# A chain of eight layers on one core: work of the mixture of experts, of the hashed mixture and of the last attention placed differently

**Trace summary.** How to read it: one execution, slowest core, us unless ns; L and a number is a source line. 1 busy time by engine, 2 the same in 40 slices (tenths; PEclk the granted TensorE clock), 3 DMA queues, 4 the chain that set the end, 5 groups by cost and what they waited for, 6 DMA issues and landing times. The chain is left out here.

```text
span 2017.0 us, 67844 instructions
## 1 busy us (share of the span) xinstructions
PE 1676.7 (83%) x27632; PEld 1293.2 (64%) x27632; DVE 1311.1 (65%) x3420; ACT 1261.4 (63%) x2248; POOL 505.5 (25%) x734
## 2 busy tenths in 40 slices
PE   2999767765577699969997999986779999996898
PEld 2888656663233588856775666653457777775887
DVE  3788467776522567654445787767668888886565
ACT  2899334443222588838995666655657887872898
POOL 1122134444300422217885111111120000003000
PEclk9999768887699799979998999999989999996999
DMA  7000000000000100000000000000020000000000
GB/s 292 16 3 3 1 1 1 2 2 1 1 4 3 64 3 3 3 2 2 1 2 1 2 2 2 2 2 1 1 85 3 3 3 3 3 3 1 13 18 18
DMA packets 10003, 29.11 MB, mean 14 GB/s; under 512 B 2122, under 2 KB 6619, under 8 KB 8548
## 3 DMA queue, kind: packets, MB, share of 16 engines
q1 hardware_dynamic: 9268, 21.95, 2.9%
q10 hardware_dynamic: 432, 2.83, 0.4%
HBM read 22.68 MB, written 2.10 MB: 12 GB/s over the span
## 5 line engine op out<-in xcount | busy, mean ns | idle before, releaser
L354 DVE TENSOR_REDUCE a_mx<-a_s 128x8 f16<-128x1024 f32 x320 | 390.7, 1221 | 147.5 <-PE a_s L676 146.6
L516 ACT ACTIVATE big<-a_s 128x1024 f32<-128x1024 f32 x256 | 262.2, 1024 | 66.9 <-PE a_s L690 66.3
L690 PE MATMUL a_s<-negident,a_mx 128*128 128x128 f16 x2560 | 198.6, 221 | 0.0
L236 POOL COPY a_vx<-a_v 128x128 f32<-128x128 f32 (+1 forms) x128 | 35.4, 277 | 649.2 <-issue 612.4
L690 PEld LDWEIGHTS a_s<-negident,a_mx 128*128 128x128 f16 x2560 | 159.6, 100 | 22.5 <-issue 0.2
L1288 POOL TENSOR_TENSOR m_h_lo<-m_h,m_h_hi 128x512 f16<-128x512 f32 x128 | 145.6, 1158 | 54.4 <-ACT m_h_hi L1276 32.8
L676 PE MATMUL a_s<-a_kst,a_qst 32*128 32x128 f16 x2560 | 128.6, 218 | 26.3 <-ACT big L516 21.9
L704 PE MATMUL a_o<-big,a_vx 128*32 128x128 f32 x4096 | 138.4, 276 | 0.0
L676 PEld LDWEIGHTS a_s<-a_kst,a_qst 32*128 32x128 f16 x2560 | 74.6, 93 | 88.3 <-issue 60.2
L1313 DVE SCALAR_TENSOR_TENSOR x_all<-m_z_ps,m_wgt_s,x_all 128x128 f32<-128x128 f32 x256 | 72.1, 344 | 90.8 <-PE m_z_ps L1244 90.4
L684 PE MATMUL a_s<-a_qst,a_kst 32*128 32x128 f16 x2560 | 127.8, 218 | 0.7 <-DVE a_mx L354 0.6
(11 more groups left out here) (353 smaller groups left out, 5439.8 us busy)
## 6 DMA issues: line engine op xcount, KB each, us to landing
pool<-in_e_w SPq DMA_DIRECT2D x2, 2048.0 KB, 10.0
ctxT<-in_ctxT ACTq DMA_DIRECT2D x1, 2048.0 KB, 9.3
x_all<-in_x SPq DMA_DIRECT2D x4, 512.0 KB, 12.6
pool<-in_m_w SPq DMA_DIRECT2D x2, 1024.0 KB, 5.9
pool<-in_z_wa SPq DMA_DIRECT2D x1, 2048.0 KB, 7.9
pool<-in_z_wb SPq DMA_DIRECT2D x1, 2048.0 KB, 12.4
out<-z_o SPq DMA_DIRECT2D x32, 64.0 KB, 1.5
mats<-in_mats SPq DMA_DIRECT2D x1, 1472.0 KB
```

The source lines that it names most:

```text
L354: dve.tensor_reduce(mx[:, p % 2, :], s_ps[:, pair(p)].rearrange("p i j t -> p (i j) t"), AX.X, ALU.max).then_inc(mx_ready, 1)
L516: act.activation(pr[:, u if NH == 1 else p // 2, pair(p)], s_ps[:, pair(p)], ACT.Exp, scale=scale).then_inc(p_ready, 1)
L690: last = pe.matmul(s_ps[:, i, j, :], mx[:, p % 2, 4 * n + j:4 * n + j + 1].broadcast_to([P, P]), m["negident"][:], start=False, stop=True, ...
```

**Timings so far.**

| | us |
|---|---|
| measured, median of three | 2019.64 |
| the profiled execution, its time | 2018.82 |
| its span | 2017.0 |
| stretch 284 to 486 (experts): TensorE, VectorE, ScalarE, GpSimd busy | 141.25, 140.39, 88.19, 101.15 of 202.00; granted clock 0.88 |
| stretch 1360 to 1480 (hashed): TensorE, VectorE, ScalarE, GpSimd busy | 85.61, 84.16, 69.77, 25.48 of 120.00; granted clock 0.93 |
| stretch 1500 to 1820 (last attention): TensorE, VectorE, ScalarE, GpSimd busy | 299.17, 261.31, 255.05, 27.79 of 320.00; granted clock 1.00 |
| statistics of three groups in a row of the experts start at | 326.23, 352.42, 377.39 |
| the preparation of the next four blocks (ready) of one group on VectorE | 327.65 to 332.57 |
| outputs z_hi and z_lo of one expert on VectorE (128x128) | 0.35 each |
| yb of one block on VectorE, and its addition to x | 0.28, and 0.29 to 0.98 |
| a 128x512 fp16 output in order: ScalarE (xe_hi, L1628), VectorE (xe_lo, L1544) | 0.60, 0.69 |

**Task.**

```python
x = x + L0_xattn(layernorm(x), ctx)             # 16 heads
x = x + L0_ffn(layernorm(x), gate_w, w1, w2)    # expert choice, 8 experts
x = x + L1_xattn(layernorm(x), ctx)             # recurrence
x = x + L1_ffn(layernorm(x))                    # attention, then top-2 of 8 experts
x = x + L2_xattn(layernorm(x), ctx, mask)
x = x + L2_ffn(layernorm(x))                    # shared FFN and hashed experts
x = x + L3_xattn(layernorm(x), ctx)             # differential, 32 half-heads
x = x + L3_ffn(layernorm(x))                    # zones

def L0_ffn(x, gate_w, w1, w2):                  # x is (32, 128, 128), k = 32
    probs = softmax(x @ gate_w).transpose(0, 2, 1)
    g, m = top_k(probs, k)
    h = gelu(x[m] @ w1[e]) @ w2[e]              # 128 to 512 to 128, per expert
    return zeros.at[m].add(g * h).astype(bfloat16)

def L2_ffn(x):                                  # token t goes to experts that a hash of t gives
    shared = silu(x @ sw1 + sb1) * (x @ sw3 + sb3) @ sw2 + sb2
    for k in range(2):
        out += gelu(x[e] @ w1[e] + b1[e]) @ w2[e] + b2[e]
    return (shared + out / 2) / 2

def L3_xattn(q, k, v):                          # a1, a2: softmaxes of two half-heads
    return ((a1 - lam * a2) @ v) * (1 - lam_init) @ out_proj
```

**Change tried.** In the experts' stage z_hi and yb move from VectorE to ScalarE (z_high, y_keep), yb of four blocks is one tile with one output and one addition, and the preparation of the next group's blocks (ready) stands one block at a time between the experts. In the hashed stage TensorE writes the turned tokens to their places by class, so that ScalarE and VectorE read and write in order; the gate and the hashed product of each half k alternate, and the turning back and the addition to x of a group stand in the next group's step. In the last attention a stacking or its copy comes ahead of the values or of the copy of the values' product, in three places.

```diff
@@ -575,10 +575,10 @@
                         exp(b, u, 1)
+                    if there(b, 1):
+                        k_keep(b + 1, v, 1)
                     if there(b, -1):
                         u_keep(b - 1, 1)
-                    if there(b, 1):
-                        k_keep(b + 1, v, 1)
                     if there(b, 0):
@@ -780,9 +780,10 @@
                         turn_back(b - 1, 0)
-                        values(b - 1, v, 1)
                     if there(b, 1):
                         stack(b + 1, v, True, 1)
+                    if there(b, -1):
+                        values(b - 1, v, 1)
                     if there(b, 0):
@@ -797,10 +798,10 @@
                         o_turn(b - 1, v)
+                    if there(b, 2):
+                        stack(b + 2, u, False, 1)
                     if there(b, 0):
                         values(b, u, 0)
-                    if there(b, 2):
-                        stack(b + 2, u, False, 1)
 
@@ -1486,7 +1487,7 @@
         z_hi, z_lo = sb("z_hi", [P, 2, E, D], F16), sb("z_lo", [P, 2, E, D], F16)
-        yb = sb("yb", [P, 2, D], BF16)
+        yb = sb("yb", [P, G, D], BF16)
         g_ps = ctx.enter_context(nc.psum_tensor("e_g_ps", [P, 512], F32))
@@ -1529,15 +1530,15 @@
             def _(dve):
-                def ready(g, u):
-                    wait(dve, gx_done, 2 * (g - 1))
-                    wait(dve, ohw_ready, G * (g - 1))
-                    for i in range(G):
-                        dve.tensor_scalar(xn[:, u, i, :], m["x"][:, G * g + i, :], m["rstd"][:, bass.ds(G * g + i, 1)],
-                                          m["nmr"][:, bass.ds(G * g + i, 1)], ALU.mult, ALU.add).then_inc(xn_ready, 1)
-                        dve.tensor_tensor(oh[:, u, i], m["iota"][:].unsqueeze(1).broadcast_to([P, E, K]),
-                                          rank[:, G * g + i, :].unsqueeze(2).broadcast_to([P, E, K]), ALU.is_equal)\
-                            .then_inc(oh_ready, 1)
+                def ready(g, u, i):
+                    if i == 0:
+                        wait(dve, gx_done, 2 * (g - 1))
+                        wait(dve, ohw_ready, G * (g - 1))
+                    dve.tensor_scalar(xn[:, u, i, :], m["x"][:, G * g + i, :], m["rstd"][:, bass.ds(G * g + i, 1)],
+                                      m["nmr"][:, bass.ds(G * g + i, 1)], ALU.mult, ALU.add).then_inc(xn_ready, 1)
+                    dve.tensor_tensor(oh[:, u, i], m["iota"][:].unsqueeze(1).broadcast_to([P, E, K]),
+                                      rank[:, G * g + i, :].unsqueeze(2).broadcast_to([P, E, K]), ALU.is_equal)\
+                        .then_inc(oh_ready, 1)
 
@@ -1553,35 +1554,25 @@
 
-                def keep_z(g, u, e):
+                def z_low(g, u, e):
                     n = E * g + e
-                    p = prob[:, u, e:e + 1]
-                    dve.wait_ge(z_done, n + 1)
-                    if e == 0:
-                        dve.wait_ge(gw_ready, 2 * (g + 1))
-                        wait(dve, y_done, g - 1)
-                    dve.tensor_scalar(z_hi[:, u, e, :], z_ps[:, 0:D], p, None, ALU.mult).then_inc(zhi_ready, 1)
                     dve.wait_ge(zhi_ready, n + 1)
-                    dve.scalar_tensor_tensor(z_lo[:, u, e, :], z_ps[:, 0:D], p, z_hi[:, u, e, :], ALU.mult, ALU.subtract)\
-                        .then_inc(z_ready, 1)
-
-                def finish(g, i):
-
-                    if i == 0:
-                        dve.wait_ge(y_done, g + 1)
-                    wait(dve, x_done, G * g + i - 1)
-                    dve.tensor_scalar(yb[:, i % 2, :], y_ps[:, i, 0:D], 1.0 / WS, None, ALU.mult).then_inc(y_read, 1)
-                    dve.wait_ge(y_read, G * g + i + 1)
-                    x = m["x"][:, G * g + i, :]
-                    dve.tensor_tensor(x, x, yb[:, i % 2, :], ALU.add).then_inc(x_done, 1)
+                    dve.scalar_tensor_tensor(z_lo[:, u, e, :], z_ps[:, 0:D], prob[:, u, e:e + 1], z_hi[:, u, e, :], ALU.mult,
+                                             ALU.subtract).then_inc(z_ready, 1)
+
+                def finish(g):
+                    dve.wait_ge(y_read, g + 1)
+                    x = m["x"][:, G * g:G * g + G, :]
+                    dve.tensor_tensor(x, x, yb[:], ALU.add).then_inc(x_done, 1)
 
                 def statistics(g):
-                    dve.wait_ge(x_done, G * (g + 1))
+                    dve.wait_ge(x_done, g + 1)
                     for i in range(G):
...
 
-                ready(0, 0)
+                for i in range(G):
+                    ready(0, 0, i)
                 for half in range(2):
@@ -1591,31 +1582,32 @@
                     if before:
-                        keep_z(g - 1, 1 - u, E - 2)
+                        z_low(g - 1, 1 - u, E - 2)
                     if more:
-                        ready(g + 1, 1 - u)
+                        ready(g + 1, 1 - u, 0)
                     if before:
-                        keep_z(g - 1, 1 - u, E - 1)
+                        z_low(g - 1, 1 - u, E - 1)
+                    if more:
+                        ready(g + 1, 1 - u, 1)
                     for e in range(E - 2):
-                        keep_z(g, u, e)
+                        z_low(g, u, e)
+                        if more and e < 2:
+                            ready(g + 1, 1 - u, 2 + e)
                         if more and e in (1, 2):
                             x_low(g + 1, 1 - u, e - 1)
-                        if before and e >= 4:
-                            for i in range(2):
-                                finish(g - 1, 2 * (e - 4) + i)
                         if more and e in (3, 4):
...
                     if before:
+                        finish(g - 1)
                         statistics(g - 1)
...
                 dve.sem_inc(ln_ready, 1)
-                keep_z(NG - 1, 1, E - 2)
-                keep_z(NG - 1, 1, E - 1)
-                for i in range(G):
-                    finish(NG - 1, i)
+                z_low(NG - 1, 1, E - 2)
+                z_low(NG - 1, 1, E - 1)
+                finish(NG - 1)
                 statistics(NG - 1)
@@ -1627,6 +1619,18 @@
                                    g_ps[:].rearrange("p (i e k) -> p e i k", i=2, e=E), ACT.Copy).then_inc(xhi_ready, 1)
+
+                def z_high(g, u, e):
+                    act.wait_ge(z_done, E * g + e + 1)
+                    if e == 0:
+                        act.wait_ge(gw_ready, 2 * (g + 1))
+                        wait(act, y_done, g - 1)
+                    act.activation(z_hi[:, u, e, :], z_ps[:, 0:D], ACT.Copy, scale=prob[:, u, e:e + 1]).then_inc(zhi_ready, 1)
+
+                def y_keep(g):
+                    act.wait_ge(y_done, g + 1)
+                    wait(act, x_done, g)
+                    act.activation(yb[:], y_ps[:, :, 0:D], ACT.Copy, scale=1.0 / WS).then_inc(y_read, 1)
 
@@ -1637,13 +1641,22 @@
                         act.activation(h[:, e % 2], h_ps[:, e % 2], ACT.Gelu_apprx_tanh, scale=1.0 / WS).then_inc(h_ready, 1)
+                        if e >= 2:
+                            z_high(g, u, e - 2)
+                        elif g > 0:
+                            z_high(g - 1, 1 - u, E - 2 + e)
                         act.wait_ge(h_ready, n + 1)
...
                             keep_tokens(g + 1, 1 - u, e - 3)
+                        if e == 6 and g > 0:
+                            y_keep(g - 1)
 
                 over_batches(act, step, NG)
+                z_high(NG - 1, 1, E - 2)
+                z_high(NG - 1, 1, E - 1)
+                y_keep(NG - 1)
 
@@ -1701,7 +1714,7 @@
                         pe.wait_ge(gw_ready, 2 * (g + 1))
-                        wait(pe, y_read, G * g)
+                        wait(pe, y_read, g)
                     for e in (2 * part, 2 * part + 1):
@@ -1773,7 +1786,7 @@
         yT = sb("yT", [P, 64, 8])
-        x_ps, a_ps, y_ps, t_ps = ps("x_ps", [P, G, P]), ps("a_ps", [P, 4, 512]), ps("y_ps", [P, 512]), ps("t_ps", [P, G, P])
+        x_ps, a_ps, y_ps, t_ps = ps("x_ps", [P, 8, 64]), ps("a_ps", [P, 4, 512]), ps("y_ps", [P, 512]), ps("t_ps", [P, G, P])
         ln_ready, pow_ready, stats_ready, steps = sem("ln_ready"), sem("pow_ready"), sem("stats_ready"), sem("steps")
@@ -1808,12 +1821,23 @@
 
+                def finish(g):
+                    dve.wait_ge(y_turned, g + 1)
+                    for i in range(G):
+                        x = m["x"][:, G * g + i, :]
+                        last = dve.scalar_tensor_tensor(x, t_ps[:, i, :], 0.25 / WS, x, ALU.mult, ALU.add)
+                    last.then_inc(x_done, 1)
+
+                def statistics(g):
+                    dve.wait_ge(x_done, g + 1)
+                    for i in range(G):
+                        last = dve.bn_stats(m["stats"][:, G * g + i, :], m["x"][:, G * g + i, :])
+                    last.then_inc(stats_ready, 1)
+
                 def x_low(g, u):
...
                     wait(dve, r_done, 2 * (g - 1))
```

(55 more changed lines are left out.)

**Outcome.** Faster: a run takes 3.6% less time than it did.

The changed kernel takes 1947.7 us (median of four runs, 1946.05 to 1949.14), the kernel before 2020.43 us beside it; the ratio is 0.9641 with a 95% interval of 0.9628 to 0.9655.

A forecast was written before the change was run, and what follows sets the result against it. Each of three changed stages was judged by what TensorE waits for in it. Gains of 38 (experts), 20 (hashed stage) and 3 us (last attention) sum to 61 us, so about 1960 us, 8 times in 10 between 1937 and 1986.

The forecast's parts named there:

- Experts, 38 us: Experts' stage: seven full groups give about 38 us of the 51.5 us TensorE waited and what the clock returns.
- the estimate of 20 us for a group of eight experts: Experts' stage: at 2.0 to 2.7 us an expert a group takes about 20 us, where two took 25.6 on average.
- about 12 was forecast: Experts' stage: VectorE's work of 17.5 us a group falls to about 12.
- Hashed stage, 20 us: Hashed stage: tokens written in place and work put behind other work remove about 20 of 28.7 us of TensorE's waits.
- the waits named, 28.7 us: Hashed stage: TensorE waited 9.6 us for tokens, 9.6 for the gated product, 9.5 for the output's copy; most goes.
- Last attention, 3 us: Last attention: TensorE waits 21.9 us for the exponentials; values behind the slots' stacking should return about 3 us.
- The feared way to a slower kernel: Experts' stage: ScalarE's hop costs each of 64 experts 0.7 us more (45 us), kernel 2040 us; chance of slower 0.03.

**Why the prediction was right in the total and wrong in its terms.**

The main cause of the 72.7 us is the order of VectorE's work in the experts' stage: by itself it gives 30.3 us, the largest part. Before, VectorE prepared the next four blocks in one clump between two experts' outputs; there is one z buffer, which holds an expert's output until VectorE has written its high and low parts (z_hi, z_lo), so TensorE stood until the clump had passed, and ran at reduced clock after it. With that preparation spread over four gaps and nothing else changed in the stage, it went from 209.3 to 179.0 us, though VectorE was as busy as before (140.72 us, 142.50 before). Moving each expert's high part and the block outputs from VectorE to ScalarE as well, as the whole change does, took it on from 179.0 to 162.3 us. With the clump alone put back into the changed kernel it went from 162.3 to 185.5 us. Two stretches of the kernel before show the pause and what follows (after the stretch and its length: TensorE, its weight loads, VectorE, ScalarE, GpSimd, granted clock):

```profile
329.30:333.40 4.10, 0.13 (x6) 0.05 (x8) 3.96 (x6) 1.23 (x2) 3.82 (x5) 0.90 0.02 4
333.40:339.80 6.40, 6.40 (x72) 5.51 (x73) 1.40 (x4) 1.23 (x2) 1.73 (x2) 0.53 0.00 0
```

VectorE is busy 3.96 of 4.10 us and TensorE 0.13; for 6.4 us after it TensorE works at a mean of 0.53 of full speed, near the lower of its two levels, 1.2 GHz. Over the stage the clock rose from 0.87 to 0.93 with the spread alone, and TensorE's busy time fell by 11.2 us.

Point by point:

- The forecast was 1960 us, the time is 1947.7. The sum was 38 us for the experts, 20 for the hashed stage and 3 for the last attention; measured were 47.0, 8.0 and 16.5. The errors (+9, -12, +13.5) partly cancel; that the total came within about 12 us of the time is in part luck.
- Experts, 38 us: the mechanism held and the size was too low. The step that failed was the estimate of 20 us for a group of eight experts, at 2.0 to 2.7 us each, which charged a new hop through ScalarE to every expert (seven groups of 25.6 less 20 us make 39 us, put down as 38). In the changed kernel a group takes 18.1 us (statistics at 337.05 and 355.12 us), 2.3 an expert, and the quickest experts 1.8. The five groups between the first and the sixth statistics took 128.6 us before and 90.3 after, 38.3 of the 47.0 us; the rest came at the two ends of the stage. VectorE's work fell to 13.5 us a group (107.89 in eight), where about 12 was forecast. The hop does not cost more than it saves: with the high part of z back on VectorE the stage took 164.8 us, 2.5 more. Apart from the clump it is the block outputs that count: with them back on VectorE the stage took 174.7 us, 12.4 more.
- Hashed stage, 20 us: the waits named, 28.7 us for the tokens, the gated product and the output's copy, did go, to 5.1; the step that failed was to book most of them as gain and no new wait in their place. The strided copies went as said, from 2.46 and 2.45 us to 0.58 and 0.68. But with the new order TensorE waits 12.2 us for the second gated product's low part, so its waits fell by 11.4 us (28.7 to 17.3) and not by 20; with the copies in order and the old order there is no such wait. TensorE's busy time grew by 4.3 us (85.61 to 89.95) at a lower clock (0.94 to 0.88). With the use of that low part put later its wait was 7.1 us and the stage took 101.5 us.
- Last attention, 3 us: the step that failed was the size of the term, a guessed small part of TensorE's own wait for the exponentials (21.9 us, which fell to 14.2). The gate was ScalarE's queue: its copy of the stacked queries waited for a stacking that TensorE did only behind the product with the values, and the copies and exponentials after it waited too. That wait of ScalarE's fell from 18.5 to 4.1 us. The stacking put ahead of the values, alone in the kernel before, gave 13.1 of the 16.5 us, and put behind them again in the changed kernel it cost 11.7.
- The feared way to a slower kernel, 0.7 us more for each of 64 experts by the hop, did not come: an expert went from 3.2 us (25.6 us a group) to 2.3. Its sum was loose too, as 45 us more and 20 less make 2045 us, not 2040.

ScalarE's wait for the stacking in the kernel before (us in total, times, longest), not seen in TensorE's list:

```profile
ACT a_qst L511 <- PE a_stack L643: 18.5, 34, 1.5
```

Within a stage VectorE's and GpSimd's instructions also lengthen each other, and in the two pairs that follow VectorE's took longer when GpSimd's had started first. In the changed kernel a one-hot tile took 1.40 us when it started 0.04 us after a GpSimd subtraction; started 0.04 us before one it took 0.42, and the subtraction 1.40 instead of 1.16. The gated product's low part took 1.52 us when it started 0.45 us after GpSimd's low part of the hashed product, and 0.69 when it started first. The Trainium skill ("SBUF — State Buffer", section "Who interferes with whom") says that a VectorE instruction with two inputs in SBUF contends with a GpSimd instruction that reads SBUF; both of these VectorE instructions have two such inputs, and the trace agrees. In the experts' stage this did not undo the gain, as TensorE's waits for z_lo fell to 4.9 us all the same; in the hashed stage the extra 0.8 us (1.52 less 0.69) are half of the 1.65 us that TensorE waits in such a group. No run took this away: in the one waiting group whose low part took 0.69 us, the high part before it took 1.43 instead of 0.43, again just behind a GpSimd start, and TensorE waited 1.84 us.

What stays open is how the 8.0 us of the hashed stage would repeat. The same code of that stage took 105.6, 109.0, 113.9 and 114.0 us in four profiles, and the one of before 117.0 and 124.8, by how many groups ran at the lower clock. At full clock a group takes 13.5 us before, 12.7 with the copies in order alone, 11.6 with the whole change and 10.9 with the low part used later; that order is firm, the stage's sum is not. In the last attention only 8.8 of the 16.5 us are TensorE's idle time; the other 7.7 are busy time of the same 6720 matmuls at the same clock of 0.98, and why it fell no run here shows. The stacking put ahead alone, in the kernel before, had 5.0 us of it (323.48 to 318.47), beside 8.1 us less idle time.

**What to carry to other kernels.**

Where one buffer passes between two engines, work that only has to be done some time belongs in small pieces between its turns: the same work in one piece cost 30.3 us of 209.3. Before a copy is placed on an engine, look at which instruction stands ahead of it there and what that one waits for; the gain sat in ScalarE's queue, and of the 13.1 us that one moved stacking gave, TensorE's wait for the exponentials showed 8.6 (21.9 to 13.3). A new order brings its own wait, and a stage whose pauses lower the clock has to be judged by its groups at equal clock.

**What the hardware showed that was not expected.**

The clock after the same pause is not always the same. In the changed kernel TensorE waited 1.65 us for the low part in two groups that follow each other. After the first the granted clock stayed at 1.00, after the second it fell to 0.56 and 0.50 (stretch, TensorE busy, weight loads, VectorE, ScalarE, GpSimd, clock):

```profile
1349.10:1351.00 1.90, 0.25 (x2) 0.11 (x2) 1.86 (x3) 0.14 (x1) 1.16 (x1) 1.00 0.00 0
1351.00:1353.00 2.00, 2.00 (x52) 1.67 (x51) 2.00 (x9) 0.00 (x0) 0.00 (x0) 1.00 0.03 8
...
1362.40:1364.00 1.60, 1.54 (x11) 0.81 (x12) 1.60 (x7) 0.00 (x0) 0.00 (x0) 0.56 0.03 10
1364.00:1366.00 2.00, 2.00 (x42) 2.00 (x40) 0.81 (x5) 0.00 (x0) 0.00 (x0) 0.50 0.00 0
```

With the use of the low part put later the waits in that place were 0.95 us, and the clock stayed at 1.00 from 1342 us on.

A stride costs the copy but not the transpose. In the hashed stage ScalarE wrote 512 fp16 elements a partition at a stride in 2.46 us, and VectorE, which also read one input at that stride, in 2.45; in order they took 0.58 and 0.68. TensorE's fp32 transposes, which now write to PSUM at a stride instead, take what they took; the row of the changed kernel is

```profile
L1933 PE MATMUL s_x_ps<-mats,s_xn x32: 272/273/472, 1311.8 to 1397.2; 128*128 128x128 f32 x32
```

and that of the kernel before

```profile
L1915 PE MATMUL s_x_ps<-mats,s_xn x32: 272/273/476, 1360.4 to 1456.9; 128*128 128x128 f32 x32
```

The Trainium skill ("Advanced Engine Details and Errata", section "PSUM Cachelines") says that any access pattern in PSUM that is not contiguous slows matmuls down much. For these transposes the measurement says otherwise: a median of 273 ns with and without the stride, and four in a row in 0.63 to 0.64 us with it and 0.63 without.
